# Second chunk's convolution split between VectorE and TensorE, and a new order of the weights' quantisation in a Mamba and FFN kernel

## The diff under test

- The weights of the half `dt` = 1 in chunk 1 of the convolution are put on the diagonals of four matrices by VectorE (`diagT`); ScalarE copies that half's projection to SBUF (`xt`), and TensorE convolves with four matmuls in one bank. The taps of VectorE fall from twelve to nine, and all fillers (`warm`) in this stretch go.
- VectorE copies `xdbl` of chunk 0 in place of ScalarE. Bt is copied behind du0, C behind the first four products of E, which come ahead of the copy of duT. One product of E moves behind the first scan.
- The maxima of the last weight part, their scaled value and `sc_w` go ahead of the scan that makes `rest`; the reciprocal goes behind du1, and GpSimd's products with it wait for du1.
- `end_states(0)` goes ahead of `exponents(3)`, and the later `exponents` ahead of the turned strip or of `gathered`.
- ScalarE lifts the first two weight parts one state sooner; VectorE rounds the first part one state sooner.

```diff
-FILL = (25, 4, 6, 14, 4, 4)
+FILL = (25, 4, 6)
...
-            ("xin", 1, 1): 6, "z": 5, ("xp", 0): 1, ("dp", 0): 2, ("xp", 1): 3, ("dp", 1): 4, "bc": 7, "duT": 6,
+            ("xin", 1, 1): 6, "z": 5, "conv": 1, ("xp", 0): 2, ("dp", 0): 1, ("xp", 1): 3, ("dp", 1): 4, "bc": 7, "duT": 6,
...
+        diagT = sb("diagT", [P, TAPS, P])
+        xt = sb("xt", [P, W + HALO])
...
-                 "h1T_ready carried_ready sq_ready hT_ready xin_ready tap_ready acc_step u_ready xp_ready "
+                 "h1T_ready carried_ready sq_ready hT_ready diagT_ready xt_ready conv_ready xin_ready tap_ready acc_step u_ready xp_ready "
...
             pool.wait_ge(S["wx_scaled"], 1)
+            pool.wait_ge(S["du1_ready"], 1)
             for s in range(3):
...
             def dB_of(state):
-                if state == 0:
-                    pool.wait_ge(S["du1_ready"], 1)
...
-            def newest_tap(c, dt):
+            def newest_tap(c, dt, place):
...
-                act.wait_ge(S["xin_ready"], DT * c + dt + 1)
+                act.wait_ge(S["xin_ready"], place)
...
-            def convolved(c, dt):
-                act.wait_ge(S["acc_step"], DT * HALO * (c + 1) - DT + dt + 1)
+            def convolved(c, dt, steps):
+                act.wait_ge(S["acc_step"], steps)
...
-            for c in range(C):
-                for dt in range(DT):
-                    newest_tap(c, dt)
-            convolved(0, 0)
-            convolved(0, 1)
+            newest_tap(0, 0, 1)
+            newest_tap(0, 1, 2)
+            act.wait_ge(S["xin_ready"], 3)
+            nc.scalar.activation(xt[:, :], bank[BANK["xin", 1, 1]][:, 0:W + HALO], ACT.Copy).then_inc(S["xt_ready"], 1)
+            newest_tap(1, 0, 4)
...
-            act.wait_ge(S["xp_ready"], 1)
-            act.wait_ge(S["ones_row"], 1)
-            nc.scalar.activation(xdbl[0:NX, chunk(0)], bank[BANK["xp", 0]][0:NX, 0:W], ACT.Copy).then_inc(dtB[0], 1)
-            convolved(1, 0)
-            convolved(1, 1)
+            convolved(0, 0, DT * HALO - 1)
+            convolved(0, 1, DT * HALO)
+            act.wait_ge(S["conv_ready"], 1)
+            nc.scalar.activation(u[:, 1, chunk(1)], bank[BANK["conv"]][:, 0:W], ACT.Silu,
+                                 bias=convb[:, 1:2]).then_inc(S["u_ready"], 1)
+            convolved(1, 0, DT * HALO + HALO)
...
-                if s in (2, 4, 8):
-                    part = (2, 4, 8).index(s)
+                if s in (1, 3, 8):
+                    part = (1, 3, 8).index(s)
...
             def x_projected(c):
...
-                for dt in range(DT):
-                    pe.wait_ge(S["u_ready"], DT * c + dt + 1)
-                    last = nc.tensor.matmul(bank[BANK["xp", c]][0:NX, 0:W], xpw[:, dt], u[:, dt, chunk(c)], start=(dt == 0),
-                                            stop=(dt == DT - 1))
+                for i, dt in enumerate(range(DT) if c == 0 else range(DT - 1, -1, -1)):
+                    pe.wait_ge(S["u_ready"], DT * c + i + 1)
+                    last = nc.tensor.matmul(bank[BANK["xp", c]][0:NX, 0:W], xpw[:, dt], u[:, dt, chunk(c)], start=(i == 0),
+                                            stop=(i == DT - 1))
...
             def step_sizes(c):
...
+            projected(1, 1)
...
-            projected(1, 1)
...
-            warm(Y, FILL[3])
+            pe.wait_ge(S["diagT_ready"], 1)
+            pe.wait_ge(S["xt_ready"], 1)
+            for k in range(TAPS):
+                last = nc.tensor.matmul(bank[BANK["conv"]][:, 0:W], diagT[:, k], xt[:, k:k + W], start=(k == 0),
+                                        stop=(k == HALO))
+            last.then_inc(S["conv_ready"], 1)
...
-            warm(Y, FILL[4])
+            x_projected(1)
+            pe.wait_ge(S["u_ready"], 3)
...
-            x_projected(1)
-            warm(Y, FILL[5])
             step_sizes(1)
-            pe.wait_ge(S["bt_read"], 1)
-            for j in range(C):
-                last = transposed(bank[BANK["bc"]][:, (2 + j) * BC:(3 + j) * BC], xdbl[0:BC, tile(KEEP[j])])
-            last.then_inc(S["cp_ready"], 1)
...
             exponents(1)
...
             exponents(2)
+            pe.wait_ge(S["bt_read"], 1)
+            for j in range(C):
+                last = transposed(bank[BANK["bc"]][:, (2 + j) * BC:(3 + j) * BC], xdbl[0:BC, tile(KEEP[j])])
+            last.then_inc(S["cp_ready"], 1)
+            end_states(0)
...
             exponents(3)
-            end_states(0)
...
             exponents(4)
...
+                if s == 2:
+                    pe.wait_ge(S["E_ready"], 8 + s)
+                    exponents(4 + s // 2)
...
+                if s in (4, 6):
+                    pe.wait_ge(S["E_ready"], 8 + s)
+                    exponents(4 + s // 2)
...
-                if s in (2, 4, 6):
-                    pe.wait_ge(S["E_ready"], 8 + s)
-                    exponents(4 + s // 2)
...
-            def older_taps(c):
+            def older_taps(c, halves):
...
-                    for dt in range(DT):
+                    for dt in halves:
...
-                            dve.wait_ge(S["acc_step"], n - 1)
+                            dve.wait_ge(S["acc_step"], n - len(halves) + 1)
...
             normed(1)
+            dve.wait_ge(S["const_ready"], 2)
+            nc.vector.tensor_tensor(diagT[:, :, :], ident[:, :].unsqueeze(1).broadcast_to([P, TAPS, P]),
+                                    taps[:, 1].unsqueeze(2).broadcast_to([P, TAPS, P]), ALU.mult).then_inc(S["diagT_ready"], 1)
...
-            older_taps(0)
-            older_taps(1)
-
-            dve.wait_ge(S["bt_ready"], 1)
-            nc.vector.tensor_copy(flat(Bt), bank[BANK["bc"]][:, 0:2 * BC]).then_inc(S["bt_read"], 1)
+            older_taps(0, (0, 1))
+            older_taps(1, (0,))
+
+            dve.wait_ge(S["xp_ready"], 1)
+            dve.wait_ge(S["ones_row"], 1)
+            nc.vector.tensor_copy(xdbl[0:NX, chunk(0)], bank[BANK["xp", 0]][0:NX, 0:W]).then_inc(dtB[0], 1)
...
+            link(nc.vector.tensor_reduce(amax_w[:, PBLK[2]], blocks(wraw[:, PART[2]]), AX.X, ALU.max,
+                                         apply_absolute_value=True))
+            link(nc.vector.tensor_scalar(recip_w[:, :], amax_w[:, :], NUDGE / 6.0, LEAST * NUDGE, ALU.mult, ALU.max))
+            nc.vector.tensor_scalar(sc_w[:, :], amax_w[:, :], 1.0 / 6.0, LEAST, ALU.mult, ALU.max)
...
             nc.vector.scalar_tensor_tensor(du0[:, :, :], delta0[:, :, 0:W], carry, u[:, :, chunk(0)], ALU.mult,
...
-            link(nc.vector.tensor_reduce(amax_w[:, PBLK[2]], blocks(wraw[:, PART[2]]), AX.X, ALU.max,
-                                         apply_absolute_value=True))
-            link(nc.vector.tensor_scalar(recip_w[:, :], amax_w[:, :], NUDGE / 6.0, LEAST * NUDGE, ALU.mult, ALU.max))
-            nc.vector.reciprocal(recip_w[:, :], recip_w[:, :]).then_inc(S["wx_scaled"], 1)
-            nc.vector.tensor_scalar(sc_w[:, :], amax_w[:, :], 1.0 / 6.0, LEAST, ALU.mult, ALU.max)
+            dve.wait_ge(S["bt_ready"], 1)
+            nc.vector.tensor_copy(flat(Bt), bank[BANK["bc"]][:, 0:2 * BC]).then_inc(S["bt_read"], 1)
...
             nc.vector.tensor_tensor(du1[:, :, :], delta1[:, :, :], u[:, :, chunk(1)], ALU.mult).then_inc(S["du1_ready"], 1)
+            nc.vector.reciprocal(recip_w[:, :], recip_w[:, :]).then_inc(S["wx_scaled"], 1)
+
+            def product_of(b):
+                dve.wait_ge(S["E_ready"], b + 1)
+                product(nc.vector, b, bank[BANK["duT"]].rearrange("p (a k d) -> p a k d", a=2, k=DT)).then_inc(S["P_vec"], 1)
+
+            def starts(q):
+                dve.wait_ge(S["H_ready"], q + 1)
+                nc.vector.transpose(flat(h0T[:, q]), bank[H][:, 0:DT * P]).then_inc(S["start_ready"], 1)
+
+            dve.wait_ge(S["duT_ready"], 1)
+            for b in range(4):
+                product_of(b)
+            nc.vector.tensor_copy(duT.rearrange("p a b c -> p (a b c)"), bank[BANK["duT"]][:, :]).then_inc(S["duT_read"], 1)
...
-            dve.wait_ge(S["duT_ready"], 1)
-            nc.vector.tensor_copy(duT.rearrange("p a b c -> p (a b c)"), bank[BANK["duT"]][:, :]).then_inc(S["duT_read"], 1)
-
-            def product_of(b):
-                dve.wait_ge(S["E_ready"], b + 1)
-                product(nc.vector, b, bank[BANK["duT"]].rearrange("p (a k d) -> p a k d", a=2, k=DT)).then_inc(S["P_vec"], 1)
-
-            def starts(q):
-                dve.wait_ge(S["H_ready"], q + 1)
-                nc.vector.transpose(flat(h0T[:, q]), bank[H][:, 0:DT * P]).then_inc(S["start_ready"], 1)
-
-            for b in range(6):
-                product_of(b)
+            product_of(4)
             starts(0)
...
             def by_C(state):
...
+                    product_of(5)
...
-                if state in (3, 5, 9):
-                    part = (3, 5, 9).index(state)
+                if state in (2, 5, 9):
+                    part = (2, 5, 9).index(state)
```

(14 more changed lines are left out.)

## The computation

```python
h = _layernorm(x, ln_g, ln_b);  h = h + (h @ sq_w + sq_b)
u, z = jnp.split(h @ in_proj_w, 2, axis=-1)          # 256 channels each
u = jax.nn.silu(_causal_dwconv(u, conv_w, conv_b))   # 4 taps along time
dt, Bm, Cm = jnp.split(u @ x_proj_w, [8, 24], axis=-1)
delta = jax.nn.softplus(dt @ dt_w + dt_b)
A = -jnp.exp(A_log)                                  # 16 states per channel
h_t = exp(delta_t * A) * h_(t-1) + delta_t * B_t * u_t
y = (sum over states of h_t * C_t + u * D) * jax.nn.silu(z)
y = y @ out_proj_w;  y = y * (y @ srw_w + srw_b);  a = residual + res_scale * y
x = x + _layernorm(a)
x = x + _layernorm(_L0_ffn_ref(_layernorm(x), w_gate, w_up, w_down))  # activations and weights in blocks of 16, fp4
```

## Where the time went without the edit

| | |
|---|---|
| time, median of 3 runs | 87.5 us (87.5 to 87.51) |
| the profiled execution: time, span of its slowest core | 87.53 us, 85.7 us |
| spans of the 8 cores | 84.2 to 85.7 us |
| granted TensorE clock, mean of a core | 0.991 to 1.0 |
| busy: TensorE, VectorE, ScalarE, GpSimd | 72.4, 64.9, 51.7, 54.4 us |
| convolution of both chunks on VectorE | 11.8 to 16.6 us from the start |
| first and last state scan start | 28.4 us, 59.3 us |

### Profiler output for the unedited kernel

One profiled execution on the slowest core, in us unless ns is written; L12 is line 12 of the kernel. 1 busy time (PEld: TensorE's weight loads), 2 busy tenths in 40 slices (PEclk: granted clock), 3 DMA queues, 4 the chain that ended last, 5 costly groups with the idle time before them and its releaser, 6 DMA issues.

```text
span 85.7 us, 1749 instructions; the slowest of 8 cores (84.2 to 85.7 us)
## 1 busy us (share of the span) xinstructions
PE 72.4 (84%) x621; PEld 59.4 (69%) x621; DVE 64.9 (76%) x148; ACT 51.7 (60%) x117; POOL 54.4 (63%) x71
## 2 busy tenths in 40 slices
PE   2993999999989989487599999899889997949830
PEld 2981888646767867375579989697589984639730
DVE  2338559779999799794999999999358765489920
ACT  0932276685879758997979887978730231406130
POOL 6137998000599999999999999960002697084050
PEclk9999999999999999999999999999999999999999
DMA  0968100000268465700000000000000000000002
GB/s 13 166 185 255 36 0 0 0 8 8 61 190 126 143 206 133 128 7 0 0 4 8 0 0 0 0 0 8 0 0 0 0 0 0 0 4 8 0 0 61
DMA packets 3805, 3.76 MB, mean 44 GB/s; under 512 B 506, under 2 KB 2772, under 8 KB 3796
## 3 DMA queue, kind: packets, MB, share of 16 engines
q1 hardware_dynamic: 3236, 3.17, 14.9%
q10 hardware_dynamic: 560, 0.48, 3.1%
HBM read 3.50 MB, written 0.15 MB: 43 GB/s over the span
## 4 chain that ended last, share of the span: by engine, by line
PE 49%; DVE 18%; ACT 12%; issue 6%; DMA 5%; POOL 5%; POOLq 1%; ACTq 1%; DVEq 0%
PE bank L510 24%; PE bank L594 6%; DMA xs<-in_x 5%; ACT bank L424 4%; DVE hs L905 4%; ACT E L416 4%; ACT hc L432 3%; PE bank L607 2%; PE bank L553 2%; PE bank L544 2%; PE bank L536 2%; POOL sc L349 2%; PE bank L736 2%; POOL rs L344 2%; PE bank L740 1%
## 5 line engine op out<-in xcount | busy, mean ns | idle before, releaser
L510 PE MATMUL bank<-ident 128*128 128x128 f32 x175 | 25.5, 291 | 4.7 <-ACT hc L432 3.1
L510 PEld LDWEIGHTS bank<-ident 128*128 128x128 f32 x175 | 21.1, 150 | 8.2 <-ACT hc L432 4.6
L905 DVE TENSOR_TENSOR_SCAN hs<-bank,h0T,dB 128x256 f32<-128x256 f32 x32 | 21.8, 733 | 0.8 <-ACT bank L424 0.5
L323 POOL TENSOR_TENSOR dB<-du,Bbc 128x512 f32<-128x512 f32 x16 | 20.5, 1297 | 0.0
L424 ACT ACTIVATE bank<-delta,negA 128x256 f32<-128x256 f32 x32 | 14.0, 476 | 3.6 <-DVE hs L905 3.6
L221 POOL TENSOR_TENSOR E<-E,duT 128x512 f32<-128x512 f32 x8 | 10.4, 1295 | 0.0
L416 ACT ACTIVATE E<-bank 128x512 f32<-128x512 f32 x16 | 9.0, 598 | 1.8 <-PE bank L594 1.8
L510 PE MATMUL bank<-ident,hs 128*128 128x128 f32 x64 | 9.7, 274 | 0.1
L510 PE MATMUL bank<-ident,hc 128*128 128x128 f32 x64 | 9.4, 274 | 0.0
L432 ACT ACTIVATE hc<-bank,Ct 128x256 f32<-128x256 f32 x21 | 8.8, 469 | 0.8 <-PE bank L510 0.8
L594 PE MATMUL bank<-diagA,rest 64*128 64x256 f32 x64 | 8.8, 399 | 0.3 <-ACT E L416 0.3
(11 more groups left out here) (156 smaller groups left out, 120.0 us busy)
## 6 DMA issues: line engine op xcount, KB each, us to landing
Bbc<-b_rows SPq DMA_DIRECT2D x7, 256.0 KB, 4.0
head<-in_head ACTq DMA_DIRECT2D x1, 320.0 KB, 5.6
Bbc<-b_rows SPq DMA_DIRECT2D x2, 128.0 KB, 3.6
wraw<-in_w_down SPq DMA_DIRECT2D x1, 176.0 KB, 5.2
xs<-in_x SPq DMA_DIRECT2D x1, 128.0 KB, 2.7
xs<-in_x ACTq DMA_DIRECT2D x1, 128.0 KB, 4.6
wraw<-in_w_gate SPq DMA_DIRECT2D x1, 128.0 KB, 4.8
wraw<-in_w_up SPq DMA_DIRECT2D x1, 128.0 KB, 4.7
```

The source lines that it names most:

```text
L323: nc.gpsimd.tensor_tensor(dB[:, state % HR], du1[:, :, :], row, ALU.mult).then_inc(S["dB_ready"], 1)
L510: return nc.tensor.matmul(out, src, ident[0:m, 0:m], start=start, stop=stop, is_transpose=True)
L905: nc.vector.tensor_tensor_scan(hs[:, state % HSR, dt], bank[DECAY[state % 2]][:, dt * W:(dt + 1) * W], dB[:, state % HR, dt], h0T[:, q, dt ...
```

## Expected

VectorE, ScalarE and GpSimd take turns at the end, with GpSimd capping the gain: 1.15 + 0.15 = 1.3 us, 87.5 - 1.3 = 86.2, plus 0.1 for new waits gives 86.3 us; range 85.7 to 87.1 us.

## Timing with the edit

New time over old: 0.9919, so faster.

| | before | after |
|---|---|---|
| ratio of the times, 95% interval | | 0.9919 (0.9894 to 0.9945), 0.7 us of 87.5 |
| median and range of five executions | 87.5 us (87.46 to 87.51) | 88.13 us (86.63 to 88.19) |
| the profiled execution | 87.53 us | 88.17 us |
| its slowest core, busy: TensorE, VectorE, ScalarE, GpSimd | 72.4, 64.9, 51.7, 54.4 us | 73.9, 65.4, 51.3, 54.6 us |
| its granted TensorE clock, mean of a core | 0.991 to 1.0 | 0.972 to 1.0 |

The ratio is formed from the two fast executions of the changed kernel, 86.63 and 86.9 us, and leaves out the three slow ones of 88.13 to 88.19 us, in each of which two or three cores ran at a lower granted clock for a while. One core of the 86.9 us execution did so too; only that of 86.63 us had none. The last three experiments are about these falls of the clock.

A forecast was written before the change was run, and what follows sets the result against it.

The forecast's parts named there:

- the cap by GpSimd: From 22.34 us on GpSimd never pauses, so its slack and earlier start limit the gain to about 1.3 us.
- Ahead of the scans: Before the scans, three tap steps (1.2 us) go to TensorE; the second scan comes 0.4 to 0.7 us sooner.
- In the loop: Through states 2 to 8, ScalarE's waits for exponents (1.8 us in all) mostly go, adding another 1 us by state 8.
- The danger that the prediction named: Fourth exponents group 0.7 us later behind the end states; with du1 late for GpSimd, 87.9 us; chance of slower 0.10.
- GpSimd's start: GpSimd's start moves only 0.1 to 0.2 us sooner, as the reciprocal now follows du1.
- the sum: GpSimd's slack of 1.15 us plus 0.15 us makes a gain of about 1.3 us.
- The step that failed: GpSimd's product for state 11 ends 1.15 us before its scan; a gain of about 1.3 us reaches the end unshortened.

The follow-up runs named there:

- The last three experiments: The changed kernel with six fillers back (ratio 1.0176), with TensorE's old order without fillers (median 90.92 us), and with that order and eight fillers (ratio 1.0063).

## Looking back

### Why the prediction came out as it did

The forecast was 86.3 us, 1.2 us faster, within 85.7 to 87.1 us. Measured was a ratio of 0.9919 (0.9894 to 0.9945), about 86.8 us, from executions of 86.63 and 86.9 us; for these direction and range held, and one term, the cap by GpSimd, was mis-sized. The other three executions took 88.13 to 88.19 us, more than the 87.5 us before, for a reason that the forecast did not have (last paragraph).

**The main cause of the outcome** is the convolution on TensorE, passed on through GpSimd. Three of the convolution's tap steps less on VectorE bring du1 (the second chunk's step sizes times u, which GpSimd's inputs of the scans are made from) and GpSimd's queue forward; on a core at full clock the scans ended 0.76 us sooner. With all twelve tap steps back on VectorE and everything else as changed, they ended 0.9 us later than in the changed kernel and 0.1 us later than before, though the first scan was still 0.8 us sooner than before. The convolution on TensorE alone, with the rest in its old order, was not tried. And GpSimd also sets the limit: with its three products of weights and scales left out, the changed kernel took 0.9849 of the time before, and the scans ended 1.39 us sooner than before, while leaving them out of the kernel before changed nothing (1.0, 0.9976 to 1.0024).

**Ahead of the scans.** The step said that the second chunk's projection comes 1.1 us sooner on VectorE, the border scan 0.3, the first exponentials 1.1 and the second scan 0.4 to 0.7. Measured from the first tap step they came 1.30, 0.38, 1.18 and 0.71 us sooner. The first Softplus was put 0.8 us sooner and came 0.38, as it waited for the first step sizes behind both projections; this cost next to nothing, for VectorE was busy with the weights until 0.06 us before the border scan.

**In the loop.** Another 1 us by state 8 was forecast from exponents ahead of strips and gathering. It was 0.67 us (1.38 in all). The 0.45 us waits of ScalarE for exponents in the loop went, but the wait before the fourth group grew to 1.41 us, since it now stands behind the end states; in total ScalarE waited 2.3 us for exponents, not less than the 1.8 before. The danger that the prediction named, the fourth group 0.7 us later behind the end states, came at half its size: its first exponential started 0.35 us later than before (15.35 against 15.00 behind the first tap step), and the second scan was sooner all the same. With the loop's order, the two lifts and the first rounding put back, the scan of state 8 came 0.67 us later and the end of the scans 0.03 us later: behind the cap this part is worth nothing. The lead from ahead of the scans, 0.71 us, and what the cap lets through, 0.76, lie close together here.

**GpSimd's start.** It was put 0.1 to 0.2 us sooner. It came 0.44 us sooner and its first scan input 0.87, as the first weight product no longer runs beside du1. Then it waited 0.57 us for the E behind the late exponents, so from its first product of E on it was 0.24 us sooner: near the 0.15 us of the sum, but by another way, and so by luck.

**The step that failed** is "the slack is 1.15 us, so the gain is 1.15 + 0.15 = 1.3 us, passed on to the end unshortened". The 1.15 us were the room between GpSimd's input for state 11 and the scan that reads it, and that scan did come 1.36 us sooner, 0.03 us behind the end of its input (48.31 + 1.30 = 49.61 against 49.64), so that this room too was used up. But the same queue has other readers. Its three products of weights and scales ended only 0.53, 0.17 and 0.41 us before TensorE read them; with GpSimd 0.24 us sooner that makes room for 0.77, 0.41 and 0.65 us, and TensorE read them 0.74, 0.38 and 0.60 us sooner, each time 0.05 us behind GpSimd. Behind the third, VectorE waited 0.36 us for TensorE to turn the result of a scan, and the scans' lead of 1.35 us at state 12 shrank to 0.76. With the scaling one state sooner in GpSimd's queue and the same work, the scans ended 0.37 us sooner.

**What the prediction left out.** It counted the dropped fillers as a gap for the convolution and did not ask what they did for the clock. Fillers are transposes on TensorE whose result nobody reads. In the changed kernel the clock fell on 8 of 40 cores (counted are those with a mean granted clock of 0.982 or lower, eight cores in each of five executions). The two of them that were profiled fell to 0.50 about 8.5 us behind the first tap step and ended their scans 1.6 us later. Four of five executions had such a core, and the median of all five is 88.13 us. Of the kernel before no core fell among 304 in 38 executions (lowest mean 0.986). With TensorE's old order in this stretch and its eight fillers none of 40 fell there, and with that order without fillers 24 of 48; this order costs 1.3 us of the scans' lead. In the new order six fillers in two lumps did not help (16 of 48), nor did fourteen ahead of the two projections, in the kernel with all taps back on VectorE (12 of 32). Shown is that the eight fillers, four behind each projection, keep the clock in the old order; whether fillers can keep it in the new order, and at what price, was not tried beyond those two, and why the clock falls on some cores stays open.

### What to carry to other kernels

An engine's slack is the smallest over everything that reads from its queue, side work included, not that of its main product; list each reader with the end of what it reads before a gain is passed to the end. Where a change drops fillers, look at the granted clock of all cores in several executions, as the slowest core decides the time: here one core in five fell, and four executions in five had such a core. A part of a change that speeds up stages ahead of a limit is tested by undoing it alone: here the loop's reordering moved the scan of state 8 by 0.67 us and the end by 0.03.

### What the runs showed of the hardware

The granted clock on core 2 of the changed kernel by stretches (columns: stretch, its length, then busy us and instructions of TensorE, its weight loads, VectorE, ScalarE and GpSimd, then clock, DMA share, GB/s): full speed (2.4 GHz) through a run of matmuls of 40 columns, then 9 rows, then full size, and the half (1.2 GHz) from 20.0 to 23.4 us while TensorE was busy without a pause.

```profile
14.00:18.00 4.00, 4.00 (x21) 2.34 (x20) 3.42 (x9) 3.02 (x6) 1.23 (x4) 1.00 0.00 0
18.00:20.00 2.00, 1.92 (x10) 1.14 (x10) 1.91 (x4) 1.68 (x3) 0.00 (x0) 1.00 0.03 8
20.00:22.00 2.00, 2.00 (x9) 1.31 (x10) 1.58 (x4) 0.88 (x2) 0.34 (x1) 0.50 0.36 25
22.00:23.40 1.40, 1.40 (x8) 0.98 (x9) 0.51 (x1) 0.86 (x2) 1.40 (x3) 0.50 0.89 187
```

Core 1 did the same work at 1.00 throughout, so the same program falls on one core and not on its neighbour. The Trainium skill, "TensorE: Matmul & The Clock Gate", section "What's actually happening", says that the throttled state is the default and activity releases it. The two levels in this trace, 1.00 and 0.50, are those that it names; but here the clock fell right behind stretches in which the profile has TensorE busy for 4.00 of 4.00 and 1.92 of 2.00 us, so its busy time alone does not tell whether a core keeps the clock.

A product of GpSimd ran half as long again while VectorE multiplied two operands from SBUF. In the kernel before the first weight product (128x384) started beside du1:

```profile
22.34 1.26 POOL L308 TENSOR_TENSOR wraw<-wraw,recip_w 128x384 f32<-128x384 f32 x1 [7.46 <-DVE recip_w L865]
```

It took 1.26 us, and 0.84 us each for the two of that size in the changed kernel, where they start behind du1; the second of that size in the kernel before took 0.84 us too. VectorE worked on du1 from 22.22 to 22.90 us, with both operands in SBUF. The Trainium skill, "GPSIMD Engine Reference", section "Key points", names contention with VectorE instructions that have two SBUF inputs; this trace agrees.
